# Attention sums in four column tiles, with the division done once for all 512 columns

### Which function is being tuned?

```python
x = x + attention(layernorm(x), ctx, ctx, tau, delta)
x = x + experts(layernorm(x))
# attention:
scores = jnp.einsum('blhe,bshe->bhls', qh, kh) * tau + delta
a = jax.nn.softmax(scale * scores, axis=-1)
out = jnp.einsum('bhls,bshd->blhd', a, vh).reshape(B, L, D) @ Wo.T + bo
# experts:
sel = jax.nn.sigmoid(xf @ expert_sel.T)
sel_val, sel_idx = jax.lax.top_k(sel, 4)
h = jnp.einsum('nd,kde->nke', xf, keys)
out = jnp.einsum('nke,kev->nv', jax.nn.relu(h) * gates[:, :, None], values)
```

### What does the change do?

The sums turn round: the spread values are the weights (32 columns, one group of four heads) and the exponentials the moving side (512 columns), so the result stands transposed already; four groups write four tiles of 32 partitions of one bank. The denominators are formed in the same way by 0/1 masks repeated over 8 columns. Their inverse is exp(-ln(d)) on ScalarE and one Newton step on VectorE. Block order goes from group to chunk first. VectorE's choice of experts for a batch moves between the maxima of the period in which that batch is normalised, and its slots come ahead of the next batch's residual. For the first two chunks ScalarE copies all keys, for the next four half of them.

```diff
-            def attend(n, v):
...
-                for t in range(T):
-                    ins = t_.matmul(psO[:, t * P:(t + 1) * P].rearrange("p (a c) -> p a c", c=PC),
-                                    PT[0][:, v, t * P:(t + 1) * P], cols,
-                                    start=(j == 0 and t == 0), stop=(j == UP - 1 and t == T - 1))
+            def rows_of(c, g):
+                return PT[0][:, c * NG + g if c < 2 else 2 * NG + g % 2, :]
+            def numerators(n, c):
...
+                pe.wait_ge(exp_done, NU * n + (NG * (c + 1) if c < 2 else NU))
+                for g in range(NG):
+                    t_.matmul(psO[HR * g:HR * (g + 1), :], Vb[n % 2][:, c, g, :], rows_of(c, g),
+                              start=(c == 0), stop=(c == 2))
+            def denominators(n, c):
...
+                for g in range(NG):
+                    ins = t_.matmul(dens[n][HR * g:HR * (g + 1), :], heads[:, c if c < 2 else 2 + g // 2, :], rows_of(c, g),
+                                    start=(c == 0), stop=(c == 2))
-            def turn_a(n):
...
-                    ins = t_.transpose(psO[:, t * P:(t + 1) * P], a_sb[:, 2 * t:2 * t + 2].rearrange("p a b c -> p (a b c)"), ident[:])
# ScalarE, ahead of everything else of a period
+            def invert(n):
+                act.wait_ge(o_ps, n + 1)
...
+                a.activation(rden[:], dens[n], ACT.Ln).then_inc(lden_done, 1)
+                act.wait_ge(lden_done, n + 1)
+                a.activation(rden[:], rden[:], ACT.Exp, scale=-1.0).then_inc(rden_done, 1)
-            def copy_aT(n):
...
# VectorE
-            def normalise(n, p):
...
+            def normalise(n):
+                dve.wait_ge(rden_done, n + 1)
...
+                v.tensor_tensor(aT[:], dens[n], rden[:], ALU.mult).then_inc(check_done, 1)
...
+                v.scalar_tensor_tensor(out=rden[:], in0=aT[:], scalar=-2.0, in1=rden[:], op0=ALU.add, op1=ALU.mult
+                                       ).then_inc(check_done, 1)
...
+                v.scalar_tensor_tensor(out=aT[:], in0=psO[:], scalar=-1.0, in1=rden[:], op0=ALU.mult, op1=ALU.mult
+                                       ).then_inc(att_done, 1)
# GpSimd
+            take_slots(0)
+            scatter(2)
             rstd2(1)
-            take_slots(0)
             scatter(len(scatters))
# order of VectorE's work, batch 1's period
             residual(0)
             norm2_stats(0)
             maxima(2, 0, 0, 4)
-            normalise(1, 0)
-            maxima(2, 0, 4, 6)
             choose(0)
-            maxima(2, 0, 6, 2 * T)
+            maxima(2, 0, 4, 5)
+            one_hot(0)
+            maxima(2, 0, 5, 2 * T)
             split_max(2, 0)
-            one_hot(0)
-            normalise(1, 1)
+            normalise(1)
             route_copy(0)
...
+            route_places(0)
+            route_number(0)
             residual(1)
# TensorE, in a period
                 scores(n, k, 0, 2)
+                if n:
+                    project_out(n - 1)
...
+                    if u == 2:
+                        numerators(n, 0)
+                    elif u == 6:
+                        numerators(n, 1)
+                    elif u == 7:
+                        denominators(n, 0)
+                denominators(n, 1)
+                numerators(n, 2)
+                denominators(n, 2)
# ScalarE, expert stage
+            for m in range(2):
+                half_keys(m, 0)
+                half_keys(m, 1).then_inc(g_k_sb, 1)
             act.wait_ge(slots_done, B - 1)
...
+                act.wait_ge(g_h_ps, m + 1)
+                half_keys(m + 2, 0).then_inc(g_kh_sb, 1)
```

More of the change, by code:

```diff
@@ L60 @@
 UN = 4
-VC = HG * E + HG
-OC = 2 * VC
-PC = P // 2
+SHARED = 6
 CNT = T * NE + NE
@@ L95, in block_kernel @@
         vt = sb("vt", [P, B, 3, D])
-        Vx = [sb(f"Vb{k}", [P, NU * OC + PC - VC]) for k in range(2)]
-        Vb = [z[:, 0:NU * OC].rearrange("p (v c) -> p v c", c=OC) for z in Vx]
+        Vx = [sb(f"Vb{k}", [P, CH * P]) for k in range(2)]
+        Vb = [z[:, 0:3 * D].rearrange("p (c g k) -> p c g k", c=3, g=NG) for z in Vx]
+        heads = sb("heads", [P, 4, HR])
         ident = sb("ident", [P, P])
@@ L145, in block_kernel @@
         PT = [sb(f"PT{k}", [P, NU, L]) for k in range(2)]
-        rd = [sb(f"rd{p}", [P, 2 * T, HG]) for p in range(2)]
-        a_sb = sb("a_sb", [P, 2 * T, 2, HR])
+        rden = sb("rden", [P, L])
         aT = sb("aT", [P, L])
@@ L235, in block_kernel @@
         psM = stack.enter_context(nc.psum_tensor("psM", [P, 512], F32))
-        mTp = psM[:, 0:256].bitcast(BF16)
-        ops = psO[:].rearrange("p (a c) -> p a c", c=PC)
+        mTp = psA[:, 1, 0:256].bitcast(BF16)
+        dens = [psM[:], psM[:], psM[:], psA[:, 0]]
         cnts = [psA[:, 0], psA[:, 0], psA[:, 0], psA[:, 3]]
@@ L300, in block_kernel @@
         stack_sb = sem("stack_sb")
+        lden_done = sem("lden_done")
+        check_done = sem("check_done")
         rden_done = sem("rden_done")
@@ L304, in block_kernel @@
         selq_set = sem("selq_set")
-        vb_zeroed = sem("vb_zeroed")
         vm1_set = sem("vm1_set")
@@ L321, in block_kernel @@
         att_done = sem("att_done")
-        aT_ps = sem("aT_ps")
-        aT_sb = sem("aT_sb")
         y_ps = sem("y_ps")
@@ L367, in block_kernel @@
         g_k_sb = sem("g_k_sb")
+        g_kh_sb = sem("g_kh_sb")
         g_v_sb = sem("g_v_sb")
@@ L563, in spread_values @@
                 if b >= 2:
-                    pool.wait_ge(o_ps, 2 * (b - 1))
+                    pool.wait_ge(o_ps, b - 1)
                 vb = Vb[b % 2]
[L566 to L577, removed]
+                for c in range(2):
+                    g.tensor_tensor(vb[:, c].rearrange("p g (h e) -> p g h e", h=HG),
+                                    vt[:, b, c].rearrange("p (g h e) -> p g h e", g=NG, h=HG),
+                                    vmask[:, c:c + 1, :].rearrange("p a h -> p a h ()").broadcast_to([P, NG, HG, E]), ALU.mult)
+                for a in range(2):
+                    ins = g.tensor_tensor(vb[:, 2, 2 * a:2 * a + 2].rearrange("p g (h e) -> p g h e", h=HG),
+                                          vt[:, b, 2, 64 * a:64 * a + 64].rearrange("p (g h e) -> p g h e", g=2, h=HG),
+                                          vmask[:, 2 + a:3 + a, :].rearrange("p a h -> p a h ()").broadcast_to([P, 2, HG, E]),
+                                          ALU.mult)
                 ins.then_inc(vb_set, 1)
@@ L595, in _ @@
                             base=-(P // 2), channel_multiplier=1).then_inc(vmask_set, 1)
-            for vb in Vx:
-                g.memset(vb[:], 0.0).then_inc(vb_zeroed, 1)
             pool.wait_ge(vmask_set, 2)
[L599 to L607, removed]
+            g.tensor_copy(heads[:].rearrange("p m (h e) -> p (m h) e", h=HG),
+                          vmask[:].rearrange("p m h -> p (m h) ()").broadcast_to([P, 4 * HG, E])).then_inc(den_set, 1)
             spread_keys(0, 0)
@@ L707, in copy_shifts @@
                 act.wait_ge(mT_ps, n + 1)
-                for gi in (half, half + 2):
+                for gi in (2 * half, 2 * half + 1):
                     a.copy(qs[k][3 * HR:P, gi, :], mTp[gi * HR:(gi + 1) * HR, :]).then_inc(mT_sb, 1)
@@ L715, in exps @@
                     a.activation(PT[0][:, v, :], psB[v % 2][:], ACT.Exp, scale=SCALE).then_inc(exp_done, 1)
-            def copy_aT(n):
-                act.wait_ge(aT_ps, n + 1)
+            def invert(n):
+                act.wait_ge(o_ps, n + 1)
                 if n:
-                    act.wait_ge(y_ps, n)
-                a.copy(aT[:], psO[:]).then_inc(aT_sb, 1)
+                    act.wait_ge(att_done, n)
+                a.activation(rden[:], dens[n], ACT.Ln).then_inc(lden_done, 1)
+                act.wait_ge(lden_done, n + 1)
+                a.activation(rden[:], rden[:], ACT.Exp, scale=-1.0).then_inc(rden_done, 1)
             def copy_xn2T(n):
@@ L746, in _ @@
                 more = n + 1 < B
+                if n:
+                    invert(n - 1)
                 if more:
@@ L752, in _ @@
                 copy_shifts(n, k, 1)
-                if n:
-                    copy_aT(n - 1)
                 if more:
@@ L759, in _ @@
                     copy_stack(n + 1, 1 - k, 2, NG)
-                late = 2 * (n == 2)
-                exps(n, k, 2, 4 + late)
+                exps(n, k, 2, 4)
                 if 0 < n < B - 1:
                     norm2(n - 1)
-                exps(n, k, 4 + late, 6 + late)
+                exps(n, k, 4, 6)
                 if 0 < n < B - 1:
                     copy_xn2T(n - 1)
-                exps(n, k, 6 + late, 7 + late)
+                exps(n, k, 6, 7)
                 if 0 < n < B - 1:
                     exp_logits(n - 1)
-                exps(n, k, 7 + late, 9)
+                exps(n, k, 7, 9)
                 if n + 2 < B:
@@ L774, in _ @@
             norm2(2)
-            copy_aT(3)
+            invert(3)
             copy_xn2T(2)
```

(131 more changed lines are left out.)

### What did one profiled run look like?

The page is one execution under the profiler, slowest core; times in us unless marked ns, Lnnn a source line. Parts: engine busy times, 40 slices in busy tenths (PEclk is TensorE's granted clock), DMA queues, the critical chain, the costliest instruction groups (busy, mean ns, idle before and its releaser), DMA issues.

```text
span 380.7 us, 7550 instructions
## 1 busy us (share of the span) xinstructions
PE 233.8 (61%) x2381; PEld 184.8 (49%) x2382; DVE 194.0 (51%) x707; ACT 128.9 (34%) x322; POOL 170.2 (45%) x253
## 2 busy tenths in 40 slices
PE   0797988979832987554961699526723999423000
PEld 0465786868721873233741488315612888212000
DVE  5787373596753737931950167203501677005764
ACT  2333748637503532300522257104310777101000
POOL 7388032381573378574067200770473001760770
PEclk9989999998985999855895589855955999656555
DMA  4999994000110011611343146313422563221321
GB/s 130 385 314 292 291 363 184 0 2 1 32 52 28 16 41 43 201 55 34 118 143 110 48 148 215 106 48 124 140 78 60 165 218 143 55 82 69 87 78 41
DMA packets 28584, 45.12 MB, mean 119 GB/s; under 512 B 4763, under 2 KB 10127, under 8 KB 28559
## 3 DMA queue, kind: packets, MB, share of 16 engines
q1 hardware_dynamic: 23599, 36.24, 29.8%
q0 software_dynamic: 4096, 8.40, 7.4%
q10 hardware_dynamic: 864, 0.16, 0.2%
HBM read 22.77 MB, written 22.02 MB: 118 GB/s over the span
## 4 chain that ended last, share of the span: by engine, by line
PE 41%; issue 19%; DVE 18%; another core or an unknown queue 10%; ACT 4%; DMA 3%; SPq 3%; DVEq 1%; POOL 0%; ACTq 0%; POOLq 0%
PE psB L1560 8%; PE psO L1401 5%; PE psA L1551 4%; PE psB L1561 4%; PE psM L1580 3%; PE psO L1580 3%; DVE xn L1289 3%; DVE mx L890 3%; DMA PT<-in_L_xcond_Wo_dram 2%; PE psO L1582 1%; PE psB L1381 1%; PE psM L1422 1%; DVE OH L955 1%; DMA out_dram<-xn 1%
## 5 line engine op out<-in xcount | busy, mean ns | idle before, releaser
L550 POOL DMA_INDIRECT sorted_rows<-xn_sb,slots x64 | 62.9, 983 | 52.2 <-DVE slots L1080 34.2
L1230 DVE TENSOR_SCALAR PT<-psB 128x512 f32<-128x512 f32 x32 | 22.1, 691 | 104.5 <-remote 61.0
L1561 PE MATMUL psB<-PT 128*64 128x64 f32 x512 | 51.0, 244 | 29.8 <-issue 29.7
L1560 PE MATMUL psB<-PT 128*64 128x64 f32 x512 | 50.9, 243 | 27.5 <-issue 27.5
L1560 PEld LDWEIGHTS psB<-PT 128*64 128x64 f32 x512 | 40.5, 151 | 40.4 <-issue 40.4
L1561 PEld LDWEIGHTS psB<-PT 128*64 128x64 f32 x512 | 40.9, 151 | 27.2 <-issue 27.2
L649 POOL DMA_INDIRECT qs<-result_rows,slots x32 | 30.4, 949 | 50.6 <-DMA result_rows<-Vb 41.4
L649 POOL DMA_INDIRECT PT<-result_rows,slots x32 | 30.3, 945 | 47.3 <-DMA result_rows<-Vb 38.2
L1237 DVE COPY PT<-keys_sb 128x128 f32 x256 | 42.1, 227 | 10.2 <-issue 9.0
L1401 PE MATMUL psO<-Vb,PT 128*128 128x128 f32 x320 | 41.1, 276 | 0.4 <-issue 0.4
L1401 PEld LDWEIGHTS psO<-Vb,PT 128*128 128x128 f32 x320 | 39.9, 192 | 2.6 <-issue 0.9
(11 more groups left out here) (205 smaller groups left out, 473.4 us busy)
## 6 DMA issues: line engine op xcount, KB each, us to landing
sorted_rows<-zero SPq DMA_DIRECT2D x32, 256.0 KB, 3.8
result_rows<-Vb SPq DMA_DIRECT2D x32, 256.0 KB
PT<-sorted_rows SPq DMA_DIRECT2D x16, 256.0 KB
Ks<-sorted_rows SPq DMA_DIRECT2D x16, 256.0 KB
sorted_rows<-xn_sb,slots POOLq DMA_INDIRECT x64
out_dram<-xn SPq DMA_DIRECT2D x16, 64.0 KB
x_sb<-in_x_dram SPq DMA_DIRECT2D x1, 768.0 KB, 8.7
PT<-result_rows,slots POOLq DMA_INDIRECT x32
```

The source lines that it names most:

```text
L550: g.indirect_dma_start(out=xs[:, :], out_offset=bass.IndirectOffsetOnAxis(ap=slots[:, j:j + 1], axis=0), in_=xn2_sb[:, j // TOPK, :], in_o ...
L1230: v.tensor_scalar(hT[k], psB[k][:], 0.0, None, ALU.max).then_inc(g_h_sb, 1)
L1560: t_.matmul(psB[k][0:RW, c], ke[k][:, e:e + RW], xT[k][:, c], start=True, stop=True)
L1561: ins = t_.matmul(psB[k][RW:P, c], ke[k][:, e + RW:e + P], xT[k][:, c], start=True, stop=True)
```

### What were the times without the change?

| | us |
|---|---|
| median of 3 runs | 383.27 |
| lowest, highest | 378.46, 383.48 |
| the profiled execution | 382.47 |
| its span in the trace | 380.7 |
| TensorE busy | 233.8 (61%) |
| VectorE busy | 194.0 (51%) |
| GpSimd busy | 170.2 (45%) |
| ScalarE busy | 128.9 (34%) |

### What was predicted before the run?

TensorE was taken to set the pace where the change acts. Sums -7, inverse +4, scatter -4 and keys -2 made about -9 us: 374 us predicted, range 358 to 386 us.

### What happened to the run time?

The edit cost 1.5% of the run time.

| | before | after |
|---|---|---|
| median of 10 runs, same chip, us | 383.07 | 387.48 |
| lowest, highest | 378.38, 383.55 | 386.25, 389.14 |
| profiled execution, us | 382.47 | 385.32 |
| its span in the trace | 380.7 | 383.6 |
| TensorE busy | 233.8 | 228.6 |

The ratio of the times is 1.0149, with a 95% interval of 1.0105 to 1.0193: the changed kernel is 1.5% slower. It follows the means of the ten runs; the quotient of the two medians is 1.0115.

What follows compares the result with a forecast made beforehand.

Steps and rivals of the forecast that it cites:

- cheaper sums: Weighted sums in the three overlapped attention periods: some 15 us saved on TensorE, half of it counted, -7 us.
- The inverse: Between last sum and projection: five ScalarE and VectorE passes of some 0.7 us, net loss 1 us a batch, +4 in all.
- The tiles: Attention's weighted sums: four tiles run side by side, 5.4 us a batch instead of 10.3, about 5 us saved.
- The halts: Waits of 16.94 and 12.88 us during GpSimd's scatters: both stay, the first ends about 4 us sooner, -4 us.
- The key copies: First chunk of the expert stage: ScalarE's copies of the keys bring about 2 us.
- The rival: Attention's sums: the four tiles do not overlap, 21.6 us a batch, about 415 us; no chance of its own given.
- the slow side: Whole kernel: slower by over 2%, given a chance of 0.17.

### Why was the prediction wrong?

The main cause, as a run on the chip shows it: the change uses Ln and Exp by turns on ScalarE, and in its trace each of the four Ln and of the four Exp that follow them has a load of a function table ahead of it, eight loads of 1.28 us, five of them on the way from the sums to the projection. With a single load, behind which both functions ran, and nothing else changed, the kernel took 381.58 us, a ratio of 0.9933 to the kernel before (0.9895 to 0.9971), where the change as made has 1.0149 (1.0105 to 1.0193). The last projection started 6.39 us sooner, and the five loads, those that no other wait covers, make 6.4 us. The loss was 4.4 us by the medians and 1.5%, or 5.7 us, by the ratio, so the loads are the whole of it and a little more. They are not the whole miss: without them the gain is 0.7%, some 3 us, and not the 9 us of the forecast, of which 7 were to come from cheaper sums and 4 from an earlier end of a halt.

- **The inverse: the step that failed.** The prediction counted five passes of about 0.7 us and put the net loss at 1 us a batch. The passes were sized rightly (0.60, 0.63 and three of 0.69 us), but the loads between them were left out, because no row of before prices a change of function there: that kernel's trace has a single load, at its start. From the last normalisation ahead of it to the projection, the last batch took 6.1 us instead of 2.6, and 3.4 us with the single load: without the loads the loss is 0.8 us, near the 1 us forecast. A load took 1.28 us (1283 ns) in the trace and nothing shows beside it: Exp starts 0.02 us after the load's end. The changed kernel loaded twice for each pair of Ln and Exp, though one load in all was enough: in the run with the load by hand Exp starts 0.03 us after Ln's end.
- **The tiles: right in mechanism, wrong in worth.** Four tiles of 32 columns were forecast to run side by side, 5.4 us a batch instead of 10.3. They do: eight instructions, one group of four tiles, end within 1.04 us. The sums took 7.0 us a batch in all (two groups of batch 2, at 99.96 and 109.67 us, took 1.94 us each at a granted clock of 0.50), so 3.3 us were saved and not 5. The forecast that half of 15 us saved on TensorE would reach the end failed: TensorE was busy for 2.6 us less in 26, but with the change's order of VectorE's work the period between the first two projections was 26.7 us instead of 25.7, and 25.4 with one table. With one table and the old order it was 22.6 us; of the 8.4 us by which this kernel was then ahead of the kernel before, 3.4 were left at the last projection.
- **The halts: right in place, wrong in worth.** Halts of 16.94 and 12.88 us, in which the prediction had all engines but GpSimd stand still while it scatters a batch, were expected to stay and the first to end about 4 us sooner. (16.94 us is ScalarE's wait; VectorE worked on to 110.27 us and stood still for 10.27.) The first ended 3.5 us sooner (117.08 instead of 120.55 us). But it had caught batch 3's last maximum and the inverse, which then ran behind it, so the next projection gained 0.7 us only. With the order of before put back but the table loads kept, batch 3's maxima were done 16 us sooner (102.7 instead of 118.4 us), and the kernel took 388.68 us (1.0133, 1.0077 to 1.0190), no faster: ScalarE stood still for 16.68 us instead.
- **The key copies: right, as far as the runs show it.** About 2 us were forecast at the first chunk for ScalarE's copies. With VectorE copying all keys the first key matmul came 2.3 us later (0.8 us of it stood already at the last projection), and the ratio was 1.0234 instead of 1.0149, 0.85% or some 3 us, with intervals that overlap a little.
- **The rival.** The strongest case for the other side was that the tiles would not overlap, at 415 us. They do (eight instructions within 1.04 us); the slow side came by a way that the prediction did not name.

How the remaining gain splits without the table loads isn't settled: leaving out the Newton step moved the ratio from 0.9933 to 0.9893 and putting the order back instead did the same, both with overlapping intervals.

### What carries over to other kernels?

A chain of activation functions is priced by the tables as well as by the passes, here 1.28 us a load beside 0.60 and 0.63 us a pass: look in the trace for table loads between them, and where one table serves all, load it once. Work taken off a busy engine is worth only what the next wait leaves of it: here other engines stood still beside a scatter (ScalarE for 18.0 us with one table and the old order) until it was through, and part of what the cheaper sums had gained was lost there.

### What did the runs show of the hardware that was not expected?

- While GpSimd issued batch 0's 16 indirect scatters (1.26 us apart), other engines stood still for part of it (VectorE for 10.27 us before and 5.79 after; ScalarE for 16.68 us with the order of before put back and 18.02 with that order and one table), and went on 3.1 to 3.7 us after the last one started: 117.01 and 120.55 us before, 114.00 and 117.08 after, 114.80 and 118.51 with the order of before put back, 110.15 and 113.86 with that order and one table. What they waited for stands in the trace's semaphore updates: a signal of TensorE, for matmuls whose recorded ends are past. It came at 120.52 us for matmuls recorded to end at 106.86 before, at 117.05 for 112.11 after, and at 118.48 for 104.94 and 113.83 for 100.25 in the other two. In the last one no semaphore that TensorE raises moved from 96.70 to 113.83 us, though matmuls are recorded up to 102.70. The trace models the ends of matmuls, so whether TensorE itself stood still or only its signals came late is open, and so is what held it. Holding the scatter back moved the halt with it: its end went from 113.86 to 132.72 us.
- TensorE's granted clock in the stretch from 90 to 120 us was 0.86 of the full level before, 0.72 after and 0.89 with the single table load (third figure from the end in these rows of busy time in stretches: before, after, single load).

```profile
90.00:120.00 30.00, 16.52 (x132) 15.18 (x131) 16.45 (x52) 8.24 (x17) 17.08 (x18) 0.86 0.11 36
90.00:120.00 30.00, 21.85 (x101) 10.52 (x99) 15.32 (x49) 12.63 (x22) 17.12 (x18) 0.72 0.10 36
90.00:120.00 30.00, 20.01 (x104) 9.09 (x104) 16.53 (x52) 11.73 (x24) 17.68 (x18) 0.89 0.10 36
```

In the changed kernel eight instructions of the sums took 1.94 us there, at 99.96 and at 109.67 us, where the granted clock was 0.50, and 1.04 us at 53.19 us, where it was 1.00: 1.87 times as long at half the clock. The clock was 0.50 from 94.53 to 111.60 us. TensorE had waited 2.63 us up to 96.22 us for VectorE's maxima, which in the changed kernel stand behind a batch's routing. That this wait set the clock isn't shown: with the single load TensorE waited 2.62 us at the same place and the clock was 0.50 from 94.08 to 100.91 us only, 0.89 over the whole stretch.
